# Two weight staging buffers instead of one, and routing, norm and gate steps rewritten and reordered, in an attention and mixture-of-experts kernel

### What is the reference?

```python
h = concat(cls, patches @ W + b, txt)            # 16 images, 165 tokens each, width 256
h = h + attention(layernorm(h))                  # 16 heads of 16, rotary, causal
x = layernorm(h)                                 # eps 1e-5
# mixture of experts, 8 experts, the best 2 of each token
logits = x @ router_w
gate_w = softmax(top2 values)                    # 1/(1+e^d) and e^d/(1+e^d)
hid = gelu(x @ w1[e] + b1[e]); out = hid @ w2[e] + b2[e]
y = sum over the token's 2 experts of gate * (layernorm(x + out) * gamma[e] + beta[e])
h = h + y
```

### What was edited?

The staging tile gets two halves, one for w1 and one for w2, each with semaphores of its own, so that the loads of the two no longer wait for each other. The small steps that negate the mean and add epsilon move from VectorE to GpSimd, two operations more in each of the two norms of a round. The one-hot compare becomes one operation instead of four. The running count per expert is kept once, in bf16, and is brought up to date in `place`; the expert's base and the first half's count are added on TensorE by three more small matmuls a round (`bases` is a new constant). The gates lose one GpSimd operation. In the orders, VectorE does the low part of w2 behind `choose` instead of ahead of `residual`, and the low part of w1 behind `place` instead of between `o_sums` and `o_norm`; ScalarE does the high part of w2 late in the round, and the gate's exponential ahead of the high part of w1; SyncE issues the loads of the weights at the head of its round.

```diff
             def load_w1(b):
-                sp.dma_start(stg[:, :].rearrange("p (a f) -> p a f", a=1),
-                             a["w1"].rearrange("e (k p) f -> p (e k) f", p=P)[:, bass.ds(b, 1), :]).then_inc(s["wst"], 16)
+                sp.dma_start(stg[:, 0, :].rearrange("p (a f) -> p a f", a=1),
+                             a["w1"].rearrange("e (k p) f -> p (e k) f", p=P)[:, bass.ds(b, 1), :]).then_inc(s["w1st"], 16)
 
             def load_w2(b):
-                sp.dma_start(stg[:, :].rearrange("p (a f) -> p a f", a=4),
-                             a["w2"].rearrange("e (k p) f -> p (e k) f", p=P)[:, bass.ds(b * 4, 4), :]).then_inc(s["wst"], 16)
+                sp.dma_start(stg[:, 1, :].rearrange("p (a f) -> p a f", a=4),
+                             a["w2"].rearrange("e (k p) f -> p (e k) f", p=P)[:, bass.ds(b * 4, 4), :]).then_inc(s["w2st"], 16)
...
             def one(b, par):
+                if there(b) and there(b - 1):
+                    await_(sp, "w1lo", b)
+                    load_w1(b)
                 if there(b + 1):
                     await_(sp, "xn_ok", b + 1)
                     load_rows(H, b + 1, s["h_in"])
+                if there(b - 1):
+                    await_(sp, "w2lo", b - 1)
+                    load_w2(b - 1)
                 if there(b - 3):
                     store_h2(b - 3)
-                if there(b) and there(b - 1):
-                    await_(sp, "wlo", 2 * b)
-                    load_w1(b)
                 if there(b):
                     spread(b, par)
                 if there(b - 1):
@@ -307,9 +306,6 @@
                     await_(sp, "x2_ok", normed)
                     await_(sp, "h2_out", stored)
                     load_rows(HR, b - 2, s["hr_in"])
-                if there(b):
-                    await_(sp, "wlo", 2 * b + 1)
-                    load_w2(b)
...
-            def rsqrt(ve, rs, nm, nb, which, b):
-                pool.wait_ge(s["ve" + which + "_ok"], b + 1)
-                nc.gpsimd.tensor_tensor(rs[:, :, :], ve[:, :, :], mhalf[:, :, :], ALU.pow).then_inc(s["rsp" + which], 1)
-                pool.wait_ge(s["rsp" + which], b + 1)
+            def rsqrt(mv, rs, nm, nb, which, b):
+                wait_apart(pool, s["ve" + which + "_ok"], b + 1, s["cleared"])
+                nc.gpsimd.tensor_scalar(rs[:, :, :], mv[:, :, 1:2], LN1_EPS, None, ALU.add).then_inc(s["rsp" + which], 1)
+                nc.gpsimd.tensor_scalar(nm[:, :, :], mv[:, :, 0:1], -1.0, None, ALU.mult)
+                pool.wait_ge(s["rsp" + which], 2 * b + 1)
+                nc.gpsimd.tensor_tensor(rs[:, :, :], rs[:, :, :], mhalf[:, :, :], ALU.pow).then_inc(s["rsp" + which], 1)
+                pool.wait_ge(s["rsp" + which], 2 * b + 2)
                 nc.gpsimd.tensor_tensor(nb[:, :, :], nm[:, :, :], rs[:, :, :], ALU.mult).then_inc(s["rs" + which + "_ok"], 1)
...
-                pool.wait_ge(s["ed_ok"], b + 1)
-                await_(pool, "scattered", 64 * b)
-                nc.gpsimd.tensor_tensor(e1[:, :, :], ed[:, :, :], consts[:, 0:1].rearrange("p (o a) -> p o a", o=1).to_broadcast([P, 2, 1]),
-                                        ALU.add).then_inc(s["gate_step"], 1)
-                pool.wait_ge(s["gate_step"], 4 * b + 1)
-                nc.gpsimd.tensor_tensor(XR[:, :, 0, D:D + 1], e1[:, :, :],
-                                        consts[:, 1:2].rearrange("p (o a) -> p o a", o=1).to_broadcast([P, 2, 1]),
-                                        ALU.pow).then_inc(s["gate_step"], 1)
-                pool.wait_ge(s["gate_step"], 4 * b + 2)
-                nc.gpsimd.tensor_tensor(XR[:, :, 1, D:D + 1], XR[:, :, 0, D:D + 1], ed[:, :, :], ALU.mult).then_inc(s["gate_step"], 1)
-                step = consts[:, 2:3].rearrange("p (o a) -> p o a", o=1).to_broadcast([P, 2, 2])
-                nc.gpsimd.tensor_tensor(dest[:, :, :], dest[:, :, :], step, ALU.add).then_inc(s["gate_step"], 1)
-                pool.wait_ge(s["gate_step"], 4 * b + 4)
-                nc.gpsimd.tensor_tensor(XR[:, :, :, D + 1:D + 2].rearrange("p a c o -> p a (c o)"), dest[:, :, :],
-                                        consts[:, 3:4].rearrange("p (o a) -> p o a", o=1).to_broadcast([P, 2, 2]), ALU.add).then_inc(s["row_ok"], 1)
+                gone = 64 * b
+                if not isinstance(b, int):
+                    gone = pool.to_reg(gone)
+                wait_apart(pool, s["ed_ok"], b + 1, s["cleared"])
+                await_(pool, "scattered", gone)
+                nc.gpsimd.tensor_scalar(e1[:, :, :], ed[:, :, :], 1.0, None, ALU.add).then_inc(s["gate_step"], 1)
+                row = XR[:, :, :, D + 1:D + 2].rearrange("p a c o -> p a (c o)")
+                nc.gpsimd.tensor_scalar(row, row, float(S), None, ALU.add)
+                pool.wait_ge(s["gate_step"], 2 * b + 1)
+                nc.gpsimd.tensor_tensor(XR[:, :, 0, D:D + 1], e1[:, :, :], minus[:, :, :], ALU.pow).then_inc(s["gate_step"], 1)
+                pool.wait_ge(s["gate_step"], 2 * b + 2)
+                nc.gpsimd.tensor_tensor(XR[:, :, 1, D:D + 1], XR[:, :, 0, D:D + 1], ed[:, :, :], ALU.mult).then_inc(s["row_ok"], 1)
...
             def w_high(b, which):
 
-                act.wait_ge(s["wst"], 32 * b + 16 * which + 16)
-                n, high = ((1, W1H), (4, W2H))[which]
-                nc.scalar.activation(high[:, bass.ds(b * n, n), :], stg[:, :].rearrange("p (a f) -> p a f", a=n),
-                                     ACT.Copy, scale=WSCALE).then_inc(s["whi"], 1)
+                n, high, landed, done = ((1, W1H, "w1st", "w1hi"), (4, W2H, "w2st", "w2hi"))[which]
+                act.wait_ge(s[landed], 16 * b + 16)
+                nc.scalar.activation(high[:, bass.ds(b * n, n), :], stg[:, which, :].rearrange("p (a f) -> p a f", a=n),
+                                     ACT.Copy, scale=WSCALE).then_inc(s[done], 1)
...
                     o_high(b - 3)
-                if there(b - 1):
-                    w_high(b - 1, 1)
                 if there(b - 2):
                     exps(b - 2, 0)
                 if there(b - 1):
@@ -539,12 +532,14 @@
                 if there(b - 3):
                     x2_turned(b - 3)
                     x2_copy(b - 3)
+                if there(b - 1):
+                    w_high(b - 1, 1)
                 if there(b + 1) and there(b):
                     xn_apply(b + 1)
+                if there(b - 3):
+                    gate_exp(b - 3)
                 if there(b):
                     w_high(b, 0)
-                if there(b - 3):
-                    gate_exp(b - 3)
...
-            def stats(link, src, st, mv, ve, nm):
+            def stats(link, src, st, mv):
 
                 for half in range(2):
                     ins = nc.vector.bn_stats(st[:, half, :], src[:, half, :])
                 link(ins, alone=True)
                 for half in range(2):
                     ins = nc.vector.bn_aggr(mv[:, half, :], st[:, half, :])
-                link(ins)
-                nc.vector.tensor_scalar(nm[:, :, :], mv[:, :, 0:1], -1.0, None, ALU.mult)
-                return nc.vector.tensor_scalar(ve[:, :, :], mv[:, :, 1:2], LN1_EPS, None, ALU.add)
+                return ins
...
             def w_low(b, which):
 
-                dve.wait_ge(s["whi"], 2 * b + which + 1)
-                n, high, low = ((1, W1H, W1L), (4, W2H, W2L))[which]
-                nc.vector.scalar_tensor_tensor(out=low[:, bass.ds(b * n, n), :], in0=stg[:, :].rearrange("p (a f) -> p a f", a=n),
+                n, high, low, made, done = ((1, W1H, W1L, "w1hi", "w1lo"), (4, W2H, W2L, "w2hi", "w2lo"))[which]
+                dve.wait_ge(s[made], b + 1)
+                nc.vector.scalar_tensor_tensor(out=low[:, bass.ds(b * n, n), :], in0=stg[:, which, :].rearrange("p (a f) -> p a f", a=n),
                                                scalar=WSCALE, in1=high[:, bass.ds(b * n, n), :],
-                                               op0=ALU.mult, op1=ALU.subtract).then_inc(s["wlo"], 1)
-
...
                 link(nc.vector.tensor_tensor(idf[:, :, :], i8[:, :, 0:2],
                                              route_c[:, 16:18].rearrange("p (a o) -> p a o", o=1).to_broadcast([P, 2, 2]), ALU.add))
-                for half in range(2):
-                    for c in range(2):
-                        ins = nc.vector.tensor_scalar(onehot[:, half, c, :], route_c[:, 0:E], idf[:, half, c:c + 1], None, ALU.is_equal)
-                link(ins)
-
-                link(nc.vector.tensor_tensor(cnt[:, :, :], onehot[:, :, 0, :], onehot[:, :, 1, :], ALU.add))
-                link(nc.vector.tensor_tensor(run[:, 1, :], run[:, 0, :], cnt[:, 0, :], ALU.add))
-                nc.vector.tensor_copy(runb[:, :, :], run[:, :, :]).then_inc(s["cnt_ok"], 1)
-                dve.wait_ge(s["cnt_ok"], b + 1)
-                nc.vector.tensor_tensor(run[:, 0, :], run[:, 1, :], cnt[:, 1, :], ALU.add)
```

(89 more changed lines are left out.)

### What did one profiled run look like?

One profiled execution on the slowest core, in us unless ns is written; L12 is line 12 of the kernel. 1 busy time (PEld: TensorE's weight loads), 2 busy tenths in 40 slices (PEclk: granted clock), 3 DMA queues, 4 the chain that ended last, 5 costly groups with the idle time before them and its releaser, 6 DMA issues. The chain is left out here.

```text
span 826.2 us, 22391 instructions
## 1 busy us (share of the span) xinstructions
PE 597.6 (72%) x7048; PEld 480.0 (58%) x7049; DVE 492.8 (60%) x1367; ACT 342.7 (41%) x734; POOL 422.3 (51%) x531
## 2 busy tenths in 40 slices
PE   6345776667776767865674410699999999999991
PEld 4233555455555555653453310598989899888771
DVE  1145777778767778675774313266666666665752
ACT  1023443444344444344432110465555555555550
POOL 4023355666555766545644320126666566666653
PEclk9767776788876788776877655799999999999996
DMA  5224333233333333332321107403332233223311
GB/s 198 72 58 110 91 95 106 80 108 96 87 107 78 108 108 94 83 105 71 103 68 34 34 17 208 155 15 53 53 52 45 46 50 45 34 40 48 46 22 20
DMA packets 76990, 62.84 MB, mean 76 GB/s; under 512 B 38805, under 2 KB 72038, under 8 KB 76550
## 3 DMA queue, kind: packets, MB, share of 16 engines
q1 hardware_dynamic: 50502, 41.29, 17.7%
q0 software_dynamic: 14224, 11.95, 9.2%
q10 hardware_dynamic: 12208, 8.88, 3.8%
HBM read 36.28 MB, written 17.54 MB: 65 GB/s over the span
## 5 line engine op out<-in xcount | busy, mean ns | idle before, releaser
L396 POOL DMA_INDIRECT slots<-XR,slotu x64 | 76.0, 1187 | 88.5 <-DVE slotu L683 69.3
L1097 PE MATMUL HP<-xh,W1H 128*128 128x256 f16 (+1 forms) x464 | 119.6, 260 | 1.7 <-issue 0.9
L1098 PE MATMUL HP<-xl,W1H 128*128 128x256 f16 (+1 forms) x464 | 118.5, 257 | 0.0
L1099 PE MATMUL HP<-xh,W1L 128*128 128x256 f16 (+1 forms) x464 | 118.5, 257 | 0.0
L1112 PE MATMUL OP<-W2H,hh 128*128 x392 | 106.8, 273 | 0.1
L1114 PE MATMUL OP<-W2H,hl 128*128 x392 | 106.8, 273 | 0.0
L1113 PE MATMUL OP<-W2L,hh 128*128 x392 | 106.8, 273 | 0.0
L1156 ACT ACTIVATE hf<-HP,b1s 128x256 f32<-128x256 f32 (+1 forms) x232 | 88.2, 431 | 23.0 <-PE HP L1099 22.3
L1337 POOL TENSOR_TENSOR xb<-X,b2s 128x512 f32<-128x512 f32 (+1 forms) x29 | 30.1, 1039 | 123.8 <-DVE r L1267 97.2
L1259 DVE TENSOR_TENSOR hl<-hf,hh 128x512 f16<-128x512 f32 (+1 forms) x116 | 72.0, 629 | 28.3 <-ACT hh L1166 28.2
L1349 POOL DMA_INDIRECT out<-y,du x49 | 81.6, 1665 | 13.9 <-issue 11.6
(11 more groups left out here) (195 smaller groups left out, 1536.3 us busy)
## 6 DMA issues: line engine op xcount, KB each, us to landing
stg<-in_w SPq DMA_DIRECT2D x32, 512.0 KB
X<-slots SPq DMA_DIRECT2D x20, 258.0 KB, 3.1
QA<-qkh SPq DMA_DIRECT2D x64, 41.2 KB, 2.1
KA<-qkh ACTq DMA_DIRECT2D x64, 41.2 KB, 2.2
out<-HR SPq DMA_DIRECT2D x16, 128.0 KB
W2L<-in_patch_t SPq DMA_DIRECT2D x6, 288.0 KB, 9.0
H<-in_txt SPq DMA_DIRECT2D x16, 91.0 KB
HR<-in_txt SPq DMA_DIRECT2D x16, 91.0 KB
```

The lines of the kernel that those rows point to most:

```text
L396: nc.gpsimd.indirect_dma_start(out=a["slots"], out_offset=bass.IndirectOffsetOnAxis(ap=slotu[0:n, half, c:c + 1], axis=0), in_=XR[0:n, hal ...
L1097: mm(out, wh, xh[:, par, k, 0:n], start=(k == 0), stop=False)
L1098: mm(out, wh, xl[:, par, k, 0:n], start=False, stop=False)
L1099: ins = mm(out, wl, xh[:, par, k, 0:n], start=False, stop=(k == KD - 1))
```

### What were the times without the change?

| | us |
|---|---|
| time, median of 3 runs | 825.2 (825.05 to 825.43) |
| profiled execution, its own time | 827.94 |
| its span | 826.2 |
| busy TensorE / VectorE / ScalarE / GpSimd | 597.6 / 492.8 / 342.7 / 422.3 |

### What was expected?

The prediction took TensorE to bound the second stage and a loop through all engines the first; 1.1 + 0.1 - 0.4 = 0.8 us a round over about 15 rounds gave 825.2 - 12 = 813 us, between 806 and 820.

### What happened to the run time?

The kernel now needs 1.7% less time.

The changed kernel took 811.1 us (median of 4 runs, 809.8 to 812.9) against 825.1 us before (median of 4 runs beside them); ratio 0.9827, 95% interval 0.9809 to 0.9845. The profiled execution took 810.7 us, its span is 808.7 us.

The account below looks back on a forecast made before the run.

Parts of the forecast that it names:

- The loop: In the first stage, a path through all engines, none of them full, was said to set the 25 us round.
- The low part of w1: VectorE operation of 1.16 us between reciprocal and end of placement; moving it behind the placement was to save 1.1 us a round.
- w2's place before the residual is off the loop: Where VectorE did the low part of w2 was said not to affect the round, as GpSimd waits over 4 us for slots.
- The routing steps against the low part of w2: Ahead of VectorE's reciprocal, 1.21 us added against a shorter compare, three counting steps removed and 0.33 us of waiting: about 0.
- The root on GpSimd: In the second norm, two small operations at 0.19 us each and one more semaphore step were to add 0.4 us a round.
- The strongest opposite case, 827 us: Each norm 0.6 us longer, reciprocal delayed 1.2 us against 1.0 saved: 0.1 us lost a round; slower had chance 0.05.
- Over about 15 rounds: The saving of 0.8 us a round was counted for about 15 rounds that close the loop, giving 12 us.
- The freer staging: The staging change was said to be off the loop, since GpSimd waits over 4 us for the slots anyway.
- the sum of 12 us: Total predicted gain: 1.1 + 0.1 - 0.4 = 0.8 us a round, over about 15 rounds.

### Why was the prediction right in its total, and where its steps were wrong?

The forecast was 813 us, between 806 and 820, and faster with 0.92; the time is 811.1. The total held, but in part by luck: the main cause was a term that had been put at nothing. The low part of w2 had run beside GpSimd's selection, on the path that closes the round, and made it 0.79 us longer in the mean of six rounds (1.76 instead of 0.97 us); with that operation alone put ahead of the residual again, the kernel took 828.9 us, and all of the gain was gone.

- **The loop: right.** The round was said to be set by a loop: VectorE places the slots, GpSimd scatters, selects, makes the rotary sums and the second norm's root, TensorE turns, makes the logits and the sums, VectorE the reciprocal and the next placement. Its stations follow one another through the round, 24.85 us before and 23.89 after. That they add up proves nothing; that delays put into them come out in the round does: 0.9 us at the norm made it 0.68 longer, and 1.5 us between the rotary sums and the root made it 1.52 longer. VectorE's total work is not the limit: with the small norm steps of each round put back on it the kernel took 807.8 us.
- **The low part of w1, said to free 1.1 us of the loop: right in kind, sized too high.** With it alone put back between reciprocal and norm the kernel took 817.6 us and the round 24.57 us: it is worth 0.68 us a round. The prediction's term was 0.4 us a round too large: the norm comes only 0.88 us earlier, since it then meets the weighted values as TensorE ends them, and the first scatter DMA takes 1.34 instead of 1.11 us beside the moved operation.
- **"w2's place before the residual is off the loop", since GpSimd waits over 4 us for the slots: wrong, and this is the main cause.** The slots' wait lies ahead of the scatter, and the operations held up lie behind it. By the stations 0.79 us a round come from here, and 0.60 from w1 (0.88 at the norm, less 0.28 at the scatter). The low part of w2 ran beside GpSimd's first operations behind the scatter, which are on the loop, and held them up: their selection took up to 1.93 us with it and 1.00 us without. With the low part of w2 alone put ahead of the residual again, the kernel took 828.9 us, 1.9% more than the changed one, and the round grew by 1.52 us: 1.0 in a GpSimd rotary sum that took 1.75 instead of 0.76 us beside it, and 0.46 by the later variance. The profile of before had the sign of it: two equal selections that took 1.93 us in one place of the round and 0.99 in another, with a 1.2 us VectorE operation beside the slow one. The Trainium skill says on its page "SBUF — State Buffer", section "SBUF: two separate sides", that a VectorE operation with two SBUF inputs and a GpSimd operation that reads SBUF take a shared pair of ports by an exclusive lock, which the one that starts first holds for its whole length. The low part reads the staging tile and the high part, both in SBUF, and these traces agree: begun 0.14 us ahead of the selection it kept its 1.21 us while the selection took 1.93 instead of 1.00, and begun behind the selection it took 2.47 us itself, and the sum after it 1.75 instead of 0.76.
- **The routing steps against the low part of w2, said to cancel ahead of the reciprocal: right.** The time from the logits' maxima to the reciprocal is 2.81 us before and 2.82 after. With the old routing steps put back the kernel took 830.7 us: the low part then delays the reciprocal by 0.80 us, and the placement is 0.14 longer; the other 0.53 of the 1.51 us by which the round grew is a wait for ScalarE's exponentials whose cause stays open. The shorter routing gives 0.13 us by itself and otherwise makes room for the move.
- **The root on GpSimd, said to cost 0.4 us: its station grew by 0.51, but the round pays nothing for it.** With the steps back on VectorE the steady round stayed at 23.89 us (the time of 807.8 us is likely 3 to 4 us lower, which these rounds do not explain): the granted clock rises from 1.2 to 2.4 GHz near the end of the weighted values, and with the shorter chain more of them ran at 1.2 GHz (2.42 and 0.70 us instead of 2.28 and 0.48). The norm came 0.35 us later after the reciprocal, and the logits' maxima 0.17 us later after the root.
- **The strongest opposite case, 827 us: no.** Its two conditions were longer norms and a delayed reciprocal; the reciprocal was not delayed. Its 0.1 us lost a round does not come out of its terms either: 0.6 for one norm and 0.2 at the reciprocal, against the 1.2 gained, still leave a gain of 0.4, and counting both norms makes it a loss of 0.2.
- **"Over about 15 rounds": too many.** All of the gain between the placements came in the first ten, 251.8 to 239.1 us; the last five took 116.0 and 116.6 us.
- **Left out: the fill.** The freer staging was called off the loop, which says nothing of the rounds that fill the pipeline. The first placement came 5.2 us earlier; the exponentials ahead of the high part of w2, alone in the kernel before, gave 3.1 of that and took 2.4 us off the time.

So the sum of 12 us was met by terms that were wrong in opposite directions: 0.4 to 0.5 us a round too much at w1 with the scatter, 0.1 too little at the root and five rounds too many on the one side, and 0.8 us a round at GpSimd's selection and 5 us of fill that were not seen on the other. The parts do not add, either. Moving the low part of w1 alone, in the kernel before, gave 827.9 us, none of the gain, since with one staging tile w2's load and the exponentials behind it came later.

### What carries over to other kernels?

Find the loop that closes a pipelined round and list its stations with their lengths. Then look at what runs beside each GpSimd station: a VectorE operation off the loop with two inputs in SBUF can lengthen it by nearly its own length (here by 1.0 us of 1.2), so place such operations where GpSimd waits anyway. A station that has slack alone need not have it when another is moved, so judge reorderings as a set, and look at the filling rounds apart.

### What did the runs show of the hardware that was not expected?

- VectorE's scalar_tensor_tensor of 128x1024 and the GpSimd operations beside it held each other up, by about the time that the other took: the gate's first step 1.27 us, where before it took 0.20, a rotary sum 1.75 instead of 0.76, the low part of w2 2.47 instead of 1.23 where it began behind GpSimd's selection. The first of the scatter's DMAs, beside its last part, took 1.34 instead of 1.11.
- Two kernels whose loops differ by 0.5 us in one station had the same steady round, 23.89 us to within 0.02, with the granted clock rising in the same work; some kernels with longer loops had rounds that went up and down (25.2 to 25.9 us with the low part of w2 ahead of the residual, 24.8 to 26.0 with the old routing steps).
- One round of each kernel (28.5 us before, 30.3 after) holds a pause ahead of the scatter's last DMA on GpSimd, 4.86 us before and 6.30 after, for which the profile shows no cause. It was not taken apart.
